# Fewer row maxima before the first scores, an earlier shift transfer, and an output copy in four parts, in a cross-attention kernel

## The diff under test

Of the first batch's first keys, two pieces in place of three are made ahead of all maxima; four maxima stand before each of the third and the fourth. Behind them come one maximum in place of two before each of the next four items, two before the following four (as before), four before each piece of the values (as before), and two in place of four before each piece of the second half of keys; the rest up to 60 follows. So 60 maxima in place of 64 precede the first scores. The first unit's shift transfers are issued before the first value load. The last output copy is made in four pieces, each with its own signal, and the residual's matmuls ("keep") move around it.

```diff
-SOON, MAXIMA_SOON, MAXIMA_LATER = 2 * KPIECES, 2, 4
-FIRST_KEYS = KPIECES - 1
+MAXIMA_FIRST, SOON, MAXIMA_SOON, MAXIMA_LATER = 1, 2 * KPIECES, 2, 4
+FIRST_KEYS = 2
 WARM_UP = 48
-WARM_BEHIND = {("pq", 0, HALVES - 1): 12, ("fk", 0, 0): 4, ("fk", 0, 1): 4, ("fk", 0, 2): 12}
+WARM_BEHIND = {("pq", 0, HALVES - 1): 12, ("fk", 0, 0): 4, ("fk", 0, 1): 12}
...
         start = len(self.items)
-        self.take_maxima(QTILES)
-        self.add([("fk", 0, FIRST_KEYS)])
+        for j in range(FIRST_KEYS, KPIECES):
+            self.take_maxima(QTILES)
+            self.add([("fk", 0, j)])
         for n, it in enumerate(later):
-            self.take_maxima(MAXIMA_SOON if n < SOON else MAXIMA_LATER)
+            self.take_maxima(MAXIMA_FIRST if n < KPIECES else
+                             MAXIMA_LATER if SOON <= n < SOON + VPIECES else MAXIMA_SOON)
             self.add([it])
         self.take_maxima(len(period(0)) + LEAD - self.taken)
...
             load_kq(0, 1)
             sp.wait_ge(act_took, took(plan.at["pv", 0, VPIECES - 1]))
             store_v(0)
+            place_shift(0)
             sp.wait_ge(v_written, 16)
             load_v(0, 0)
-            place_shift(0)
             load_v(0, 1)
...
             ctx_high(3)
-            take_first(plan.at["fk", 0, 2])
...
-                act.activation(o_out[:, g, :], o_bank, ACT.Copy).then_inc(o_copied, 1)
+                if s < TILES - 1:
+                    act.activation(o_out[:, g, :], o_bank, ACT.Copy).then_inc(o_copied, 1)
+                    return
+                for t in range(QTILES):
+                    cols = slice(t * P, (t + 1) * P)
+                    act.activation(o_out[:, g, cols], o_bank[:, cols], ACT.Copy).then_inc(last_out, 1)
...
+            def keep(t):
+                pe.matmul(sums[t], ident[:, :], y[:, t, :], start=True, stop=False)
+
...
+            pe.wait_ge(resid_ready, QTILES * BATCHES)
+            keep(2)
             times_v(TILES - 1)
 
-            pe.wait_ge(resid_ready, QTILES * BATCHES)
-            for t in range(QTILES - 1):
-                pe.matmul(sums[t], ident[:, :], y[:, t, :], start=True, stop=False)
-            pe.wait_ge(o_copied, UNITS)
+            keep(0)
             for t in range(QTILES):
+                pe.wait_ge(last_out, t + 1)
                 for g in range(GROUPS):
                     mm = pe.transpose(ring[t][:, g * P:(g + 1) * P], o_out[:, g, t * P:(t + 1) * P], ident[:, :])
                 mm.then_inc(last_turned, 1)
-            pe.matmul(sums[QTILES - 1], ident[:, :], y[:, QTILES - 1, :], start=True, stop=False)
+            keep(1)
+            keep(3)
```

More of the change, by code:

```diff
@@ L354, in xattn_kernel @@
         out_written = sem("out_written")
+        last_out = sem("last_out")
         last_turned = sem("last_turned")
```

## The program it belongs to

```python
q_ = (q @ Wq + bq).reshape(b, lq, N_HEAD, qh)
k_ = (k @ Wk + bk).reshape(b, lv, N_HEAD, qh)
v_ = (v @ Wv + bv).reshape(b, lv, N_HEAD, vh)
scores = jnp.einsum('bqhd,bkhd->bhqk', q_, k_) / np.sqrt(qh).astype(jnp.float32)
attn = jax.nn.softmax(scores, axis=-1)
out = jnp.einsum('bhqk,bkhd->bqhd', attn, v_).reshape(b, lq, V_DIM)
out = out @ Wo + bo
x = q + out
mu = jnp.mean(x, axis=-1, keepdims=True)
var = jnp.mean(jnp.square(x - mu), axis=-1, keepdims=True)
return (x - mu) / jnp.sqrt(var + LN_EPS) * ln_g + ln_b
```

## Where the time went without the edit

| what | value |
|---|---|
| time, median of 3 runs | 1296.27 us (1286.38 to 1296.74) |
| the profiled execution's own time | 1286.38 us |
| its span | 1284.6 us |
| TensorE busy | 1253.4 us, 98% |
| VectorE busy | 1087.4 us, 85% |
| ScalarE busy | 982.5 us, 76% |
| GpSimd busy | 418.0 us, 33% |
| chain that ended last, by engine | TensorE 88%, VectorE 6%, ScalarE 4% |

### Profiler output for the unedited kernel

The page is one execution under the profiler, slowest core; times in us unless marked ns, Lnnn a source line. Parts: engine busy times, 40 slices in busy tenths (PEclk is TensorE's granted clock), DMA queues, the critical chain, the costliest instruction groups (busy, mean ns, idle before and its releaser), DMA issues.

```text
span 1284.6 us, 22857 instructions
## 1 busy us (share of the span) xinstructions
PE 1253.4 (98%) x8636; PEld 598.3 (47%) x8636; DVE 1087.4 (85%) x1972; ACT 982.5 (76%) x1894; POOL 418.0 (33%) x351
## 2 busy tenths in 40 slices
PE   8999999999999999999999999999999999999987
PEld 7644544444444454444544454444544445444323
DVE  6799789898889878998789978889788987899942
ACT  5367788777887778877787777877788777887885
POOL 5652205442072510816026340543307251021301
PEclk9999999999999999999999999999999999999999
DMA  6667273825645264732739237373463617362100
GB/s 182 199 157 175 56 159 96 150 101 101 153 93 126 86 131 123 142 87 86 144 106 185 86 78 159 95 150 102 96 158 79 124 34 136 118 133 37 35 1 17
DMA packets 49334, 143.67 MB, mean 112 GB/s; under 512 B 13604, under 2 KB 16164, under 8 KB 49220
## 3 DMA queue, kind: packets, MB, share of 16 engines
q1 hardware_dynamic: 34248, 101.94, 35.4%
q0 software_dynamic: 14832, 40.27, 12.5%
q10 hardware_dynamic: 144, 0.00, 0.0%
HBM read 87.84 MB, written 53.35 MB: 110 GB/s over the span
## 4 chain that ended last, share of the span: by engine, by line
PE 88%; DVE 6%; ACT 4%; issue 2%; POOL 0%; DVEq 0%; POOLq 0%; ACTq 0%
PE psum L1198 29%; PE psum L1164 27%; PE psum L1070 9%; PE psum L1125 7%; PE psum L1102 6%; DVE mx L919 5%; PE psum L1077 2%; PE psum L1145 2%; PE psum L1091 2%; ACT probs L808 2%; ACT probs L817 2%; PE psum L1132 1%; PE psum L1207 1%; PE psum L1115 1%; PE psum L1082 1%
## 5 line engine op out<-in xcount | busy, mean ns | idle before, releaser
L919 DVE TENSOR_REDUCE mx<-psum 128x1 f32<-128x512 f32 x1536 | 970.3, 683 | 123.6 <-PE psum L1070 123.2
L808 ACT ACTIVATE probs<-psum 128x512 f32<-128x512 f32 (+1 forms) x1592 | 838.0, 600 | 192.0 <-PE psum L1164 190.1
L1164 PE MATMUL psum<-qrys,keys 50*128 50x512 f32 (+1 forms) x1592 | 548.7, 437 | 6.6 <-ACT probs L808 5.8
L1070 PE MATMUL psum<-keys,qrys 48*128 48x512 f32 x1536 | 528.2, 437 | 5.1 <-DVE negT L952 1.5
L1164 PEld LDWEIGHTS psum<-qrys,keys 50*128 50x128 f32 (+1 forms) x1592 | 253.2, 181 | 413.8 <-ACT probs L808 377.3
L1198 PE MATMUL psum<-probs,vals 128*17 128x512 f32 (+1 forms) x3328 | 437.9, 598 | 3.5 <-ACT probs L817 1.0
L1070 PEld LDWEIGHTS psum<-keys,qrys 48*128 48x128 f32 x1536 | 241.9, 185 | 24.2 <-DVE mx L919 8.0
L586 POOL TENSOR_TENSOR high<-whole,zero 128x1604 fp32r<-128x1604 f32 (+1 forms) x21 | 53.2, 2535 | 480.4 <-ACT whole L758 450.7
L1198 PEld LDWEIGHTS psum<-probs,vals 128*17 128x17 f32 (+1 forms) x3328 | 55.1, 95 | 135.8 <-issue 107.2
L615 POOL TENSOR_TENSOR rstd<-mv,eps 128x1 f32<-128x1 f32 x32 | 6.5, 203 | 286.6 <-DVE mv L970 215.5
L1102 PE MATMUL psum<-ctxT,wparts 128*128 128x402 f32 (+1 forms) x384 | 87.5, 363 | 3.9 <-DVE negT L952 3.7
(11 more groups left out here) (104 smaller groups left out, 633.6 us busy)
## 6 DMA issues: line engine op xcount, KB each, us to landing
keys<-kparts SPq DMA_DIRECT2D x62, 401.0 KB, 9.1
vunits<-v_stage SPq DMA_DIRECT2D x8, 1768.0 KB, 6.0
vals<-vunits SPq DMA_DIRECT2D x32, 442.0 KB, 4.9
keys<-kparts SPq DMA_DIRECT2D x62, 200.5 KB, 8.0
kparts<-high POOLq DMA_DIRECT2D x15, 802.0 KB, 8.2
kparts<-whole POOLq DMA_DIRECT2D x15, 802.0 KB, 10.2
ctx_in<-in_ctxT SPq DMA_DIRECT2D x7, 1604.0 KB, 6.7
qrys<-qparts SPq DMA_DIRECT2D x62, 128.0 KB, 9.1
```

The costliest lines, as they stand in the source:

```text
L808: act.activation(probs[0:rows, s % PBUFS, h * BANK:(h + 1) * BANK], s_bank[n % SBANKS][0:rows, :], ACT.Exp, scale=SCALE).then_inc(probs_re ...
L919: dve.tensor_reduce(mx[u % 2][:, i, p, t, c:c + 1], bank, AX.X, ALU.max).then_inc(dve_took, 1)
L1070: mm = pe.matmul(bank, qrys[g][rows, p, t * P:(t + 1) * P], keys[g][rows, p, c * BANK:(c + 1) * BANK], start=True, stop=True)
L1164: pe.matmul(s_bank[n % SBANKS][0:w, :], keys[g][rows, p, kt * P:kt * P + w], qrys[g][rows, p, :], start=True, stop=True).then_inc(scores_r ...
```

## A guess before measuring

TensorE, busy for 98% of the span, was taken to set the time. 2.3 + 1.1 - 0.5, less about 1 us, gave about 2 us slower, 1298 us; the range came from 10 us between earlier runs.

## Timing with the edit

Slower: a run takes 3.0% more time than it did.

| what | before | after |
|---|---|---|
| time, median of 4 runs | 1291.33 us (1286.35 to 1296.74) | 1330.02 us (1323.57 to 1332.70) |
| ratio, 95% interval | | 1.0297 (1.0266 to 1.0328) |
| the profiled execution's own time | 1286.38 us | 1323.57 us |
| its span | 1284.6 us | 1321.8 us |
| TensorE busy | 1253.4 us, 98% | 1274.8 us, 96% |

A forecast was written before the change was run, and what follows sets the result against it.

The forecast's parts named there:

- The shifts are late, and the first scores wait for them: Lead-in: the first unit's shifts now stand before the last key piece, so first scores start about 74.7 us, 2.3 us later.
- the low half: Lead-in: the low half of the first unit's shifts is made behind one more maximum, at about 70 us.
- the 4.7 us taken over from the old trace: Lead-in: from the start of the four shift transfers to the first scores, 4.7 us, with no faster landing shown.
- An idle TensorE of 4 to 5 us: Before the first scores: TensorE idles for 4 to 5 us while the first unit's shifts land.
- The opening was to bring 0.4 us: Start of the lead-in: starting four maxima before the third key piece brings perhaps 0.4 us.
- The wide stage loses two tiles, 1.1 us: Wide stage: four maxima and two tiles move from it to the narrow stage, costing about 1.1 us for both tiles.
- The ending saves 0.5 us: Ending: the last output copy of 0.60 us is cut in four and overlapped, saving 0.5 us.
- Moving the transfers ahead of the value load: Lead-in: gains nothing, since the shifts were issued 0.03 us after VectorE had made them.
- VectorE without its backlog would give 1 us back: First scores: VectorE starts them without its backlog, which takes about 1 us off the slowdown.

## Afterwards

### Why the prediction was wrong

The prediction was 1298 us, about 2 us slower, with a range taken from the 10 us between runs of the kernel before; measured were 1330.02 us, a ratio of 1.0297 (1.0266 to 1.0328). The direction was right and the size was not.

**The main cause** is the two maxima in place of four in front of the last four key pieces, which leaves 60 ahead of the first scores and puts the turn of the first unit's shifts (its negated row maxima, which the scores need) in front of the last piece. With four there again, and every other part of the change kept, the kernel took 1293.88 us, a ratio of 1.0027 (1.0007 to 1.0048). Three losses hang on it: two stalls on shift transfers, the half clock near them, and 9.0 us in the even middle of the kernel.

- *The shifts are late, and the first scores wait for them.* Right as a mechanism, and the low half was placed rightly: 8.4 us behind the first piece by the forecast, 8.55 us measured. The step that failed is the 4.7 us taken over from the old trace for the transfers: there, GpSimd's first key store came 7.3 us behind the first of them; here two stores of 802 KB are issued 1.2 us after the first transfer, and the transfers took 11.6 us, with TensorE idle for 11.05 us in place of the 4 to 5 forecast. With the stores held until the shifts had landed, the transfers took 4.0 us and the wait was 3.36 us, just under the forecast. That small transfers are slowed by large ones of another queue fits the Trainium skill, DMA: Bandwidth & Descriptors, section "Queues, rings and completion order": each DMA engine takes turns between the queues it has work for, and a completion signal lands only after the earlier writes of that engine, across its queues. The trace agrees as far as 11.6 against 4.0 us goes; which of the two it was, no run here shows.
- *An idle TensorE of 4 to 5 us was counted at its own length only.* This is the term that was missing. The granted clock went from 1.00 to 0.50 (2.4 to 1.2 GHz) about 82 us into the changed kernel, in the stall, and came back at about 95; a second stall of 2.74 us at 130 us, where the second unit's shifts were issued beside four query stores, was followed by 0.50 from 133 to 146 us (those stores were not held back in any run, so their part in it is not shown). Between the store of the first values, at 67.77 us (the end of the value stage), and the copy of the second unit's output 18.2 us were lost, with both. Shortening the stall alone did not save it: with the turn two maxima earlier the wait was 0.63 us, and the clock of TensorE, busy for 2.18 of the 4 us from 72 to 76, still fell to 0.50 from 79 to about 103 us, ahead of that wait, and the kernel took 1321.45 us. With four maxima a piece it was busy for 3.03 of those 4 us, and the clock stayed whole; that the thin work made the difference is likely and not shown (from 72 to 78 us it is 4.03 against 4.52 us). By the Trainium skill, TensorE: Matmul & The Clock Gate, section "Part 1: The HAM clock gate", the clock is set by how busy the engine has been recently. The falls agree with that; the return does so less plainly, as the clock stayed at 0.50 from 82 to 102 us in the kernel with the earlier turn, with TensorE recorded as busy throughout. What the clock costs here by itself stays open: filling this stretch with transposes, with 60 maxima kept ahead, was not tried.
- *Nothing was forecast for the middle.* The same maxima were thought to cost the same wherever they stand. In fact each batch takes 1.3 us longer, 9.0 us between the second and the 28th unit. With one more maximum in each of the first 14 tiles in place of 10, so that later turns stand where they stood before, the delay was 24.8 us at both ends, and the kernel took 1315.72 us.
- *The opening was to bring 0.4 us.* It cost 7.2 us in the profiled execution: with the maxima moved ahead of two key pieces, TensorE was busy for 0.89 of 2 us at 22 to 24 us, and the clock was 0.50 from 24 to 40 us. With the old opening the clock stayed at 1.00 there and the value stage ended 0.1 us ahead of the kernel before. With transposes in the gaps the clock stayed whole there as well, and the stage ended 2.9 us earlier than in the changed kernel. All five traces with the new opening and no transposes in it show the fall, and the two with the old opening do not; which of its gaps is to blame is not shown. The fall need not come in every execution: two of the ten with the four maxima put back took 1288.57 and 1289.51 us at a mean clock of 0.998 and 0.996, and 16 us at half clock would by themselves take about 0.006 off (an estimate, 8 us of 1290). Over all ten, the new opening and the other parts that were kept cost 0.27%, about 3.5 us.
- *The wide stage loses two tiles, 1.1 us.* The two tiles are right (1600 narrow exponentials in place of 1592). The last units lost 3.2 us. Of this about 1.7 us can be put down to the clock, as an estimate from the granted 0.75 from 1270 to 1275 us and 0.91 from 1275 to 1280 (5 x 0.25 + 5 x 0.09).
- *The ending saves 0.5 us.* Right: 0.43 us. Moving the transfers ahead of the value load was called worthless; no run tried it by itself, and in the changed kernel the transfers again start within 0.1 us after VectorE's low half is done.
- *VectorE without its backlog would give 1 us back.* No sign of it: the first unit's delay (21.9 us) is larger than that of the first scores (16.2 us, from 72.37 to 88.61). The half clock lies over the start of this stretch, so the term by itself was not measured.

The range was set by the 10 us between the executions of the kernel before. These go with a mean granted clock of 0.997 to 0.999 or of 0.988 to 0.992, so the clock can fall in that kernel too; where it falls in the longer executions was not traced. The spread was read as noise.

### What to carry to other kernels

Where TensorE sets the time, price a change of order by the thin stretches it leaves on TensorE too, and not only by the waits on the path: in the kernel with the earlier turn, a stall of 2.62 us, with the half clock behind it, cost 5.2 us by the end of the second unit, and cutting the first stall from 11.05 to 0.63 us brought the first unit only 3.3 us forward. A transfer's time from the old trace holds only if the same neighbours are in flight; look up what other queues start while a moved transfer runs. Work taken from the lead-in of a periodic schedule shifts the later items, here each turn from tile 8 to tile 9 of a unit's 13, at 1.3 us a batch, so look at where periodic dependent steps land in each period, and let the catch-up make good exactly what was taken.

### What was not expected of the hardware

Four shift transfers of 4 KB each took 11.6 us from first issue to use beside two stores of 802 KB, and 4.0 us without them. The clock stayed at 1.2 GHz for some 16 us in the opening (24 to 40 us) and for some 24 us (79 to 103 us) in the kernel with the earlier turn, with TensorE recorded as busy throughout (in the second from 82 us on).
